# One attention turn reordered on three engines, and the second router's logits taken from the values' product

**Profile.** How to read it: one execution, slowest core, us unless ns; L and a number is a source line. 1 busy time by engine, 2 the same in 40 slices (tenths; PEclk the granted TensorE clock), 3 DMA queues, 4 the chain that set the end, 5 groups by cost and what they waited for, 6 DMA issues and landing times. The chain is left out here.

```text
span 2355.0 us, 40995 instructions
## 1 busy us (share of the span) xinstructions
PE 1958.8 (83%) x14720; PEld 1331.6 (57%) x14720; DVE 1405.3 (60%) x4037; ACT 1444.1 (61%) x2800; POOL 1267.9 (54%) x1272
## 2 busy tenths in 40 slices
PE   5713989999999999599999999208899999999998
PEld 4711556566666666366666666105466666656665
DVE  7887755454455543277777777587445455555542
ACT  6945556556566566377777776345466565656654
POOL 3302676666666666444455543114656666666665
PEclk8556999999999999799999999559899999999999
DMA  8793364455454543468887775303445454546443
GB/s 299 276 321 82 93 101 95 79 95 97 77 117 82 91 73 59 93 138 177 169 176 167 173 169 136 101 21 99 101 81 95 81 94 100 97 80 114 64 72 46
DMA packets 423420, 275.56 MB, mean 117 GB/s; under 512 B 299057, under 2 KB 402481, under 8 KB 422961
## 3 DMA queue, kind: packets, MB, share of 16 engines
q1 hardware_dynamic: 365872, 205.65, 35.2%
q0 software_dynamic: 57344, 67.29, 19.3%
HBM read 120.76 MB, written 101.71 MB: 94 GB/s over the span
## 5 line engine op out<-in xcount | busy, mean ns | idle before, releaser
L1090 DVE SCALAR_TENSOR_TENSOR hid_l<-hf,hid_h 128x512 f16<-128x512 f32 x512 | 355.1, 697 | 515.8 <-ACT hid_h L614 358.4
L1267 PE MATMUL ps<-w_l,hid_h 128*128 128x256 f16 x2048 | 558.6, 273 | 11.4 <-issue 11.2
L1266 PE MATMUL ps<-w_h,hid_h 128*128 128x256 f16 x2048 | 558.9, 273 | 9.1 <-issue 8.7
L1268 PE MATMUL ps<-w_h,hid_l 128*128 128x256 f16 x2048 | 558.6, 273 | 7.9 <-issue 7.7
L700 ACT ACTIVATE hf<-ps,b 128x512 f32<-128x512 f32 x512 | 344.9, 674 | 202.4 <-remote 108.3
L1266 PE MATMUL ps<-xt,w_h 128*128 128x512 f16 x1024 | 399.3, 390 | 42.6 <-ACT hf L700 24.1
L538 POOL DMA_INDIRECT xe<-z_d,tok x256 | 272.2, 1063 | 254.2 <-DVE gate_at L1077 174.0
L1267 PE MATMUL ps<-xt,w_h 128*128 128x512 f16 x1024 | 398.8, 389 | 3.4 <-issue 3.4
L1268 PE MATMUL ps<-xt,w_l 128*128 128x512 f16 x1024 | 398.6, 389 | 3.0 <-issue 2.8
L614 ACT ACTIVATE ys<-yb,weight 128x256 f32<-128x256 f32 x256 | 128.1, 506 | 384.8 <-DVE yb L1108 302.8
L614 ACT ACTIVATE hid_h<-hf 128x512 f16<-128x512 f32 x512 | 322.4, 630 | 16.3
(11 more groups left out here) (256 smaller groups left out, 3765.5 us busy)
## 6 DMA issues: line engine op xcount, KB each, us to landing
w_st<-fc_t SPq DMA_DIRECT2D x32, 1024.0 KB
xin<-x SPq DMA_DIRECT2D x32, 512.0 KB, 5.4
z_d<-zz SPq DMA_DIRECT2D x32, 512.0 KB, 4.0
xin<-x_d SPq DMA_DIRECT2D x32, 512.0 KB, 4.5
out<-x SPq DMA_DIRECT2D x32, 512.0 KB, 5.3
z_d<-z SPq DMA_DIRECT2D x32, 512.0 KB, 3.4
xe<-z_d,tok POOLq DMA_INDIRECT x256, 3.3
xt<-xs SPq DMA_TRANSPOSE x256
```

Source lines behind the costliest of these rows:

```text
L1090: dve.scalar_tensor_tensor(hid_l[:, n % 2, f, :], hf[:, f % HF, :], HS, hid_h[:, n % 2, f, :], ALU.mult, ALU.subtract).then_inc(s_hl, 1)
L1266: pe.matmul(dst, lh, rh, start=first, stop=False)
L1267: pe.matmul(dst, lh, rl, start=False, stop=False)
L1268: return pe.matmul(dst, ll, rh, start=False, stop=last)
```

**Old kernel.**

| | before |
|---|---|
| median of 3 runs | 2373.28 us (2367.11 to 2376.96) |
| profiled execution | 2356.77 us |
| its span in the trace | 2355.0 us |
| TensorE (PE) busy | 1958.8 us, 83% |
| VectorE (DVE) busy | 1405.3 us, 60% |
| ScalarE (ACT) busy | 1444.1 us, 61% |
| GpSimd (POOL) busy | 1267.9 us, 54% |
| bytes moved by DMA | 275.56 MB |
| stretch 1230.00 to 1245.02 us (attention): PE, DVE, ACT, POOL busy | 14.03, 11.95, 11.68, 7.70 us |
| the same stretch: granted clock, DMA share | 1.00, 0.73 |

**Reference program.**

```python
x = x + 0.5 * ffn(layernorm(x))
x = x + attn(layernorm(x))
x = x + 0.5 * ffn(layernorm(x))

def attn(x):
    q, k, v = x @ Wq.T, x @ Wk.T, x @ Wv.T
    scores = where(causal, q @ k.T / sqrt(256), -inf)
    return softmax(scores) @ v @ Wo.T

def ffn(x):                                   # 8 experts, each takes its cap = T/8 best tokens
    xn = x * rsqrt(mean(x * x) + eps) * norm_weight
    probs = softmax(xn @ router_w.T + router_b)
    gates, idx = top_k(probs.T, cap)
    h = gelu(xn[idx] @ fc1.T + fc1_b)         # 256 -> 1024
    y = h @ fc2.T + fc2_b                     # 1024 -> 256
    out = zeros.at[idx].add(y * gates)
    return out / max(zeros.at[idx].add(gates), 1e-9)
```

**Change tried.** The second router's logits are no longer made from the normalised result. With the router's weights multiplied once through the value and output weights (`router_columns`, in the scan stage), `router_products` takes from the transposed input of attention 16 more columns for each token; 8 of them become 8 extra columns of v, and 8 extra columns of the residual's input (`xa`). The values' product and the residual are then 264 columns wide, and columns 256 to 263 of `x2` are the logits but for a factor of each row and a bias, which GpSimd applies (`second_logits`). The split of z2 on ScalarE and GpSimd, its 4 transposing DMAs, and the logits' step on VectorE are gone, and the pipeline is one turn shorter. In the turn, TensorE transposes the probabilities of tiles 0 and 1 before both halves of u, and takes values 0 and 1 ahead of the transposes of tiles 2 and 3; ScalarE and VectorE take their steps in an order to match, with the second half of v's split now at the end of the same turn.

```diff
-        DEPTH = 7
+        DEPTH = 6
...
+                                 (wst[:, 3], wo_t.rearrange("(k p) e -> p k e", p=P)),
+                                 (wst[:, 4], wo.rearrange("(k p) e -> p k e", p=P))):
...
             def att_turn(c):
-                z, r, d = c - 1, c - 5, c - 6
...
                 if on(r):
                     sp.wait_ge(s_x2, TG * (r + 1))
-                    sp.dma_start(group(outf, r), x2[:, r % 2]).then_inc(s_x2st[r % 2], 16)
-                if on(d):
-                    sp.wait_ge(s_z2l, d + 1)
-                    wait(sp, s_lg, NG + d - 1)
-                    columns(z2c[:, d % 2], z2r, s_z2c)
-                    sp.dma_start(group(z_d, d), z2[:, d % 2]).then_inc(s_zst[d % 2], 16)
+                    sp.dma_start(group(outf, r), x2[:, r % 2, :, 0:D]).then_inc(s_x2st[r % 2], 16)
+                if on(r - 1):
+                    sp.wait_ge(s_z2, r)
+                    sp.dma_start(group(z_d, r - 1), z2[:, (r - 1) % 2]).then_inc(s_zst[(r - 1) % 2], 16)
...
+                steps.link(pool.tensor_tensor(zs[:, zat:zat + n, :], c, minus_half[:, 0:n, :], ALU.pow))
+                if inverse is not None:
+                    steps.link(pool.tensor_tensor(inverse, c, zs[:, zat:zat + n, :], ALU.mult))
+                return pool.tensor_tensor(zb[:, at:at + n, :], minus_m, zs[:, zat:zat + n, :], ALU.mult)
...
+            def second_logits(n):
+
+                pool.wait_ge(s_scale2, n + 1)
+                rows = slice(n * TG, (n + 1) * TG)
+                steps.link(pool.tensor_tensor(logits[:, rows, :], x2[:, n % 2, :, D:D + NE],
+                                              zs[:, WIDE + n % 2, :].unsqueeze(2).broadcast_to([P, TG, NE]), ALU.mult))
+                pool.tensor_tensor(logits[:, rows, :], logits[:, rows, :], rb[:, :].unsqueeze(1).broadcast_to([P, TG, NE]),
+                                   ALU.add).then_inc(s_fin, 1)
+
             def att_turn(c):
-                z, r, d = c - 1, c - 5, c - 6
-                if on(d):
-                    pool.wait_ge(s_z2h, d + 1)
-                    pool.tensor_tensor(z2r[:, :, 1, :], z2[:, d % 2], z2r[:, :, 0, :], ALU.subtract).then_inc(s_z2l, 1)
+                z, r = c - 1, c - 5
                 if on(r):
                     pool.wait_ge(s_mv2, r + 1)
                     wait(pool, s_z2, r - 1)
-                    row_factors(2 + r % 2, 1).then_inc(s_scale2, 1)
+                    wait(pool, s_fin, r - 1)
+                    row_factors(2 + r % 2, 1, WIDE + r % 2).then_inc(s_scale2, 1)
+                    second_logits(r)
...
                 if on(c):
+                    wait(pool, s_lge, c + (NG - WIDE + 1))
+                    row_factors(c % 2, 1, c % WIDE, sigma[:, c % WIDE:c % WIDE + 1, :]).then_inc(s_scale, 1)
...
+            def v_hi(n, h):
+                act.wait_ge(s_v, KD * n + (h + 1))
+                copy(v_h[:, n % 2, 2 * h:2 * h + 2, 0:D], bank(4 + h).rearrange("p (t d) -> p t d", d=D)).then_inc(s_vh, 1)
+
+            def v_router_hi(n):
+                act.wait_ge(s_zrw, n + 1)
+                wait(act, s_o, TG * (n - 1))
+                products = bank(7)[:, 0:2 * TG * NE].rearrange("p (t two e) -> p t two e", two=2, e=NE)
+                copy(v_h[:, n % 2, :, D:D + NE], products[:, :, 1, :]).then_inc(s_vrh, 1)
...
                 if on(a):
-                    hi_half(s_v, a, v_flat_h[:, a % 2], s_vh, 1)
+                    v_router_hi(a)
                     exponent(0)
                     exponent(1)
-                if on(d):
-                    act.wait_ge(s_z2, d + 1)
-                    wait(act, s_z2c, 16 * TG * d)
-                    copy(z2r[:, :, 0, :], z2[:, d % 2]).then_inc(s_z2h, 1)
-                if on(a):
                     exponent(2)
+                    pth(a, 0)
+                    pth(a, 1)
                     exponent(3)
                 if on(f):
                     hi_half(s_u, f, u_h, s_uh, 0)
-                if on(a):
-                    pth(a, 0)
-                    pth(a, 1)
                 if on(z):
                     act.wait_ge(s_scale, z + (NG // 2 + 1))
                     wait(act, s_zrl, z - 1)
-                    rows(zz[:, z % 2], xin[:, z % WIDE], z % 2, (0, 1))
+                    rows(zz[:, z % 2], xa[:, z % WIDE], z % 2, z % WIDE, (0, 1))
                 if on(f):
                     hi_half(s_u, f, u_h, s_uh, 1)
                 if on(a):
                     pth(a, 2)
+                    pth(a, 3)
                 if on(z):
-                    rows(zz[:, z % 2], xin[:, z % WIDE], z % 2, (2, 3)).then_inc(s_z, 1)
+                    rows(zz[:, z % 2], xa[:, z % WIDE], z % 2, z % WIDE, (2, 3)).then_inc(s_z, 1)
                 if on(f):
-                    hi_half(s_v, f, v_flat_h[:, f % 2], s_vh, 0)
-                if on(a):
-                    pth(a, 3)
+                    v_hi(f, 0)
...
...
                 if on(r):
                     act.wait_ge(s_scale2, r + 1)
                     wait(act, s_zst[r % 2], 16 * (NG // 2) + 16 * (r // 2))
-                    rows(z2[:, r % 2], x2[:, r % 2], 2 + r % 2, range(TG)).then_inc(s_z2, 1)
+                    rows(z2[:, r % 2], x2[:, r % 2], 2 + r % 2, WIDE + r % 2, (0, 1))
+                if on(f):
+                    v_hi(f, 1)
+                if on(r):
+                    rows(z2[:, r % 2], x2[:, r % 2], 2 + r % 2, WIDE + r % 2, (2, 3)).then_inc(s_z2, 1)
...
+            def router_columns(step):
+
+                dve.wait_ge(s_rr, step)
+                if step == 1:
+                    for k in range(KD):
+                        last = dve.scalar_tensor_tensor(r16[:, k, 0, :], bank(4)[:, 0:NE], -1.0 / D, rws[:, k, :], ALU.mult, ALU.add)
+                elif step == 2:
+                    last = dve.tensor_copy(wo_r[:, :, :], bank(4)[:, NE:NE + KD * NE].rearrange("p (k e) -> p k e", k=KD))
+                else:
+                    link(dve.tensor_copy(r16[:, :, 1, :], bank(4)[:, 4 * NE:4 * NE + KD * NE].rearrange("p (k e) -> p k e", k=KD)))
+                    link(dve.tensor_copy(r16_h[:, :, :, :], r16[:, :, :, :]))
+                    last = dve.tensor_tensor(r16_l[:, :, :, :], r16[:, :, :, :], r16_h[:, :, :, :], ALU.subtract)
...
+            def v_lo(n, h):
+                dve.wait_ge(s_vh, KD * n + (h + 1))
+                part = slice(2 * h, 2 * h + 2)
+                dve.tensor_tensor(v_l[:, n % 2, part, 0:D], bank(4 + h).rearrange("p (t d) -> p t d", d=D), v_h[:, n % 2, part, 0:D],
+                                  ALU.subtract).then_inc(s_vl, 1)
+
+            def router_products(n):
+
+                products = bank(7)[:, 0:2 * TG * NE].rearrange("p (t two e) -> p t two e", two=2, e=NE)
+                dve.wait_ge(s_scale, n + (NG // 2 + 1))
+                dve.wait_ge(s_vrh, n + 1)
+                dve.scalar_tensor_tensor(xa[:, n % WIDE, :, D:D + NE], products[:, :, 0, :], 1.0 / WS,
+                                         sigma[:, n % WIDE, :].unsqueeze(2).broadcast_to([P, TG, NE]), ALU.mult, ALU.mult)
+                dve.tensor_tensor(v_l[:, n % 2, :, D:D + NE], products[:, :, 1, :], v_h[:, n % 2, :, D:D + NE], ALU.subtract).then_inc(s_lge, 1)
...
                 if q == 0:
                     wait(dve, s_z2, a - 1)
                     wait(dve, s_x2st[v], 16 * (a // 2))
+                    wait(dve, s_fin, a - 1)
+                    dve.wait_ge(s_lge, NG + a + 1)
                     dve.wait_ge(s_prob, TG * (a + 1))
                     link(dve.tensor_scalar(rinv[:, :], rsum[:, v, :], WS, None, ALU.mult))
                     link(dve.reciprocal(rinv[:, :], rinv[:, :]))
                 dve.wait_ge(s_o, TG * a + (q + 1))
-                dve.scalar_tensor_tensor(x2[:, v, q, :], bank(q)[:, 0:D], rinv[:, q:q + 1], xin[:, ring, q, :],
+                dve.scalar_tensor_tensor(x2[:, v, q, :], bank(q)[:, 0:D + NE], rinv[:, q:q + 1], xa[:, ring, q, :],
                                          ALU.mult, ALU.add).then_inc(s_x2, 1)
 
...
                 if on(a):
                     biases(0)
-                    lo_half(s_vh, a, v_flat_l[:, v], v_flat_h[:, v], s_vl, 1)
                     biases(1)
+                    router_products(a)
+                    biases(2)
+                    biases(3)
+                    ptl(a, 0)
+                    ptl(a, 1)
                 if on(r):
                     dve.wait_ge(s_x2, TG * (r + 1))
                     wait(dve, s_scale2, r - 1)
                     stats(x2[:, r % 2], 2 + r % 2).then_inc(s_mv2, 1)
-                if on(a):
-                    biases(2)
-                    biases(3)
-                if on(l):
-                    group_logits(l, 7, NG)
                 if on(f):
                     lo_half(s_uh, f, u_l, u_h, s_ul, 0)
-                if on(a):
-                    ptl(a, 0)
-                    ptl(a, 1)
-                if on(f):
                     lo_half(s_uh, f, u_l, u_h, s_ul, 1)
                 if on(a):
```

(133 more changed lines are left out.)

**After the run.** New time over old: 0.9773, so faster.

| | before | after |
|---|---|---|
| median | 2368.25 us (10 runs) | 2312.23 us (10 runs) |
| ratio, 95% interval | 1 | 0.9773 [0.9746, 0.9800] |
| profiled execution | 2356.77 us | 2324.26 us |
| its span | 2355.0 us | 2322.5 us |
| mean turn of attention (31 turns) | 15.12 us | 13.75 us |

A forecast was written before the change was run, and what follows sets the result against it. TensorE was taken to bound the attention turn, by its work plus two waits. Turns 32 us plus drain 11 us minus scan 1 us made 42 us saved: 2331 us predicted, 2310 to 2358 in 8 of 10 cases.

The forecast's parts named there:

- 32 us from the turns: Attention turns: removing TensorE's two waits saves 1.0 us a turn, 32 us for 32 turns.
- 11 us from the drain: End of attention: the store of z starts right after the last normalised rows, not behind split and transposes; about 11 us.
- 1 us off for the scan: Scan stage: the small additions stand beside a stage full of transfers and cost 1 us.
- two waits in each turn: TensorE in attention: probabilities' transposes wait 0.97 us load side, 0.65 matmul side; first values 0.82 us, or 0.32 matmul side.
- the earlier release of the bank: Attention turn: bank 7 is released by `router_products` after the second maximum, removing the cause of the transposes' wait.
- 1.0 us a turn: Attention turn: matmul side gives 0.97 us, load side up to 1.8; wider matmuls take something back, leaving 1.0 us.
- The way to a slower time: Attention turn: v's second split on ScalarE and VectorE's last residual set the period, adding 1 us: about 2394 us; slower 0.06.

**Why the prediction was right in direction and range, and short in size.**

**The main cause.** TensorE's turn in attention fell from 15.12 to 13.75 us, 42.4 us over 31 turns, because all that it waited for was taken away, and it took both parts of the change to do that. The steps from 15.12 us down are measured, each turn in one profile. The new order of the three lists alone gave 14.58 us (2346.45 us, ratio 0.9930 [0.9902, 0.9958]). With the order and the logits' matmuls one turn later, so that they no longer waited for the transposes of z2, the turn was 14.11 us (ratio 0.9869 [0.9822, 0.9915]). The whole change gave 13.75 us: with it TensorE is busy for 199.96 of 200 us. The last step is the four transposing DMAs themselves. With the whole change and the split of z2 put back as work that nobody reads, the turn was 14.13 us with these transposes and 13.75 us without them (one run). With eight transposes in a turn SyncE's queue was full: it waited for 1.7 us in 200, and its cycles took 14.3 us in the middle of attention. In the last four turns, where the queue no longer loads x and has pauses, the turn went back to 13.73 to 13.77 us with the transposes of z2 still there.

**The sum.** The prediction took 32 us from the turns, 11 us from the drain and 1 us off for the scan, 42 us in all. The parts that were read make 49 us (42.4 + 12.9 - 3.5 - 2.7), and the medians differ by 56.0 us. So the direction and the main term are right by their mechanism, while the time came out 19 us under the 2331 us of the forecast: 14 us by the larger gain, and 5 us because the median before is 2368.25 us with ten runs and was 2373.28 us with three.

**What bounds the turn.** The prediction said that TensorE bounds it, with two waits in each turn on top of its work: the transposes of the probabilities for a PSUM bank that VectorE frees late, and the first values for the low halves. Right. With the router's logits out of the values' product but the old order kept, both waits stayed and the turn was 15.13 us, although ScalarE, GpSimd and the DMA queues had less to do.

**What takes the waits away.** The prediction held that the earlier release of the bank, and both halves of u's projection between transposes and values, remove them. Right, together: with the new order alone both are gone from the list, and with the whole change 0.3 us in 200 us is left. The release alone gains nothing. With VectorE's logits step moved ahead of the last two maxima and nothing else, the kernel took 2365.50 us for 2361.98 (ratio 1.0021 [1.0002, 1.0039]), and the matmul side's wait of 8.5 us in 13 turns at the transposes came back at the values, as 16.3 us for 4.2. The prediction put the load side's 0.97 us a turn at the transposes down to the bank as well, although its row names ScalarE's probabilities; that held, since the row went with the step that was moved.

**1.0 us a turn.** This is the term that was mis-sized: 1.37 us was measured, 42.4 us for a forecast 32. The prediction took the waits as the matmul records show them, 0.97 us, and not as the weight loads show them, 1.8 us; the measured gain lay between the two. A turn of 15.02 us before has 14.03 us of TensorE's busy time, and one of 13.77 us after has 13.73 us. So the idle time gave 0.95 us, about what the prediction counted, and the busy time 0.30 us more, although the values' matmuls became 3% wider; the other 0.12 us comes from the rest of the 31 turns, some of them longer before and one shorter after. The ends of matmul records are modelled, so part of the waiting may have been counted as work; no run shows this apart.

**What the router's part gives.** Here the prediction missed a mechanism. It credited the removal of z2's split and transposes with the drain and counted nothing of it in the turn. Without it the new order would have brought 0.54 us a turn: TensorE would have waited 0.76 us a turn (9.9 us over 13) ahead of the logits for the transposes, and with that wait gone the turn would still have been 14.11 us. Added one by one, the order alone (0.70%) and the router's part alone (0.50%) make 1.2%; together they made 2.3%.

**The drain, 11 us, and the scan, 1 us.** The prediction said that at the end the store of z would start right after the last normalised rows, no longer behind split and transposes. Right: from the end of these rows to the start of routing it took 14.1 us before and 3.7 us after, 10.4 us less. Another 2.5 us, which it did not count, came from the last maximum of tile 0 to the end of the rows (19.4 and 16.9 us), so the whole drain fell from 33.56 to 20.64 us. The additions in the scan took about 3.5 us, not 1, and the first turn took 2.7 us more, for which the sum had no term; 1.78 us of it is a wait of VectorE for the second half of v's split, which now stands ahead of the first maximum.

**The way to a slower time.** It was that v's second split on ScalarE, now behind two rows of another sequence, and VectorE's last residual behind it would set the turn. It did not: from 1150 to 1350 us VectorE never waits for this split, and TensorE's list of waits has one entry of 0.3 us. VectorE waits for it once ahead of the first maximum (1.78 us) and in the last three turns, when no new sequence comes in (1.23 to 1.31 us); those three are no longer than the others (13.76 and 13.77 us).

**SyncE's queue.** One transpose of 128 KB held the queue for 1.27 us and a plain DMA of 512 KB for 0.51 to 0.58 us. The Trainium skill, "Advanced Engine Details and Errata", section "X-Bar Transpose (TRN2)", says that transposing DMAs on trn2 are as fast as regular ones. By the time on the issuing queue this trace does not agree, by a factor of about 9 for each KB (1.27 / 128 against 0.58 / 512). Counted until the data has landed, the two lie nearer. Four transposes in a row hold the queue for 5.12 us and one lands 2.5 us after its issue by the median, so the estimate for 512 KB is 5.12 - 1.27 + 2.5 = 6.35 us, against 4.6 us for the plain load of x in the same stretch.

**What to carry to other kernels.**

An engine that waits twice in a turn may be held by one chain: freeing one wait moves it to the next, and only an order that puts other work across the whole chain gains. Before a turn is made shorter, add up everything that must fit into the shorter one, the time on the queue that issues DMAs included; here eight transposes and three plain DMAs fitted into 15 us unseen (the queue still waited for 1.3 us a turn) and did not fit into 13.8 us. When two parts of a change each gain little alone, time each part without the other and read the waits of both, since the one may be what lets the other pay.

**What the runs showed of the hardware.**

The time that a transposing DMA holds SyncE's queue is not constant: between 1050 and 1400 us, four of them took 5.12 to 6.21 us in the kernel after, with four in a turn, and 5.16 to 7.45 us with the four of z2 put back. Whether the queue was held by issuing or by the transfers behind it was not separated.

ScalarE and GpSimd had room that their busy time shows poorly: a copy of 1.05 us and a subtraction of 2.13 us went into each turn of 13.75 us and changed it by less than 0.01 us (one profile of each).
